# Running sums of a projection stage: triangular products replaced by transposes and VectorE scans, row statistics on ScalarE, one normalisation a group

## What was changed

In the running sums TensorE now only transposes w and w times v. VectorE forms the sums with scans along the tokens, four of 128 elements for each of the two, each starting from the last column of the group before. ScalarE no longer adds to kv; it now takes mean and variance of the rows of group g+8 (from tile 2 on) and makes the seeds of the reciprocal square roots, after which VectorE does one Newton step where it did three. VectorE normalises one group in each turn. At the start the projection weights come in three parts by columns, group 0 is loaded and normalised by itself, and two of the four modulation products that stood ahead of the projections are done among the first projections. In the last tile of the shared pass VectorE first multiplies the four accumulators by the gain into buffers, and adds them to the residual after the first routed work. The counts of the scatter-additions begin at one, since small loads of constants now use the same semaphores.

```diff
                 for m in range(NC):
                     at_ = slice(m * P, (m + 1) * P)
-                    ins = nc.tensor.matmul(bank_w[:, at_], w_t[g % 2][:, at_], tri_t[:, :], start=True, stop=True)
+                    ins = nc.tensor.transpose(bank_w[:, at_], w_t[g % 2][:, at_], ident_t[:, :])
...
                 for m in range(NC):
                     at_ = slice(m * P, (m + 1) * P)
-                    ins = nc.tensor.matmul(bank_kv[:, at_], kv_t[g % 2][:, at_], tri_t[:, :], start=True, stop=True)
+                    ins = nc.tensor.transpose(bank_kv[:, at_], kv_t[g % 2][:, at_], ident_t[:, :])
...
-            modulate(bank[2][:, :], 0, same_rows(1))
             pe.wait_ge(turn_in, 32)
             turn_group(0)
-            modulate(bank[7][:, :], 1, same_rows(1))
             for g in range(NG):
                 project(g, 0)
+                if g == 1:
+
+                    pe.wait_ge(gain_ok, 1)
+                    modulate(bank[0][:, :], 1, same_rows(1))
                 if 0 < g and g + 1 < NG:
                     turn_group(g + 1)
                 project(g, 1)
                 if g == 0:
...
-                    pe.wait_ge(ffn["s"].ev_ok, NSUB * LAST + j + 1)
+                    pe.wait_ge(left, j + 1)
                 for m in range(HC):
                     ins = nc.tensor.transpose(bank_g[j % 2][:, m * P:(m + 1) * P], gl_t[:, j % 2, m * P:(m + 1) * P],
...
+
+            def seed_spread(t, first=0, end=NSUB):
+
+                act.wait_ge(a.va_ok, t + 1 if (t, first) == (0, 0) else t + 2)
+                then(nc.scalar.activation(sv_a[:, 0, first:end], va_a[:, t % 2, first:end], ACT.Ln))
+                nc.scalar.activation(sv_a[:, 0, first:end], sv_a[:, 0, first:end], ACT.Exp, scale=-0.5).then_inc(a.sv_ok, 1)
+
+            def seed_root(t):
+                act.wait_ge(a.sq_ok, NSUB * (t + 1))
+                act.wait_ge(a.r_ok, t)
+                then(nc.scalar.activation(sv_a[:, 1, :], ss_a[:, t % 2, :], ACT.Ln, bias=eps_rms, scale=1.0 / D))
+                nc.scalar.activation(sv_a[:, 1, :], sv_a[:, 1, :], ACT.Exp, scale=-0.5).then_inc(a.ss_ok, 1)
...
 
-            def sum_kv(g):
-                act.wait_ge(a.cum, 3 * (g + 1))
-                act.wait_ge(a.sum_ok, g)
-                if g >= 2:
-                    act.wait_ge(a.y_ok, g - 1)
-                if g % G_SEQ == 0:
-                    ins = nc.scalar.activation(kv_sum[g % 2][:, :], bank[2][:, :], ACT.Copy)
-                else:
-                    for m in range(NC):
-                        at_ = slice(m * P, (m + 1) * P)
-                        ins = nc.scalar.activation(kv_sum[g % 2][:, at_], bank[2][:, at_], ACT.Identity,
-                                                   bias=kv_sum[(g - 1) % 2][:, (m + 1) * P - 1:(m + 1) * P])
-                ins.then_inc(a.sum_ok, 1)
+            def spread_of(g):
+
+                t, n = g // NSUB, g % NSUB
+                row, mean_, var_ = xr[:, g % (2 * NSUB), :], mv_a[:, t % 2, n, 0:1], mv_a[:, t % 2, n, 1:2]
+                act.wait_ge(xa_in, 16 * (g - 2 * NSUB + 3))
+
+                act.wait_ge(a.h_ok, NSUB * (t - 1))
+                act.wait_ge(a.mv_ok, g - 2 * NSUB)
+                then(nc.scalar.activation(junk_2[:, :], row, ACT.Copy, accum_out=sum_t[:, 0:1]))
+                then(nc.scalar.activation(mean_, sum_t[:, 0:1], ACT.Copy, scale=1.0 / D))
+                then(nc.scalar.activation(sum_t[:, 1:2], sum_t[:, 0:1], ACT.Copy, scale=-1.0 / (D * math.sqrt(D))))
+                nc.scalar.activation(junk_2[:, :], row, ACT.Square, scale=1.0 / math.sqrt(D), bias=sum_t[:, 1:2],
+                                     accum_out=var_).then_inc(a.mv_ok, 1)
 
             def reciprocal(g):
...
                 t, n = g // NSUB + 1, g % NSUB
-                if t < NT and n in (1, 2):
-                    square_h(NSUB * t + 2 * n - 2)
-                    square_h(NSUB * t + 2 * n - 1)
+                if g == 2:
+                    square_h(NSUB)
+                if 2 <= g < NG - NSUB + 1:
+                    square_h(g + NSUB - 1)
+                if g > 0 and n == 0:
+                    seed_root(g // NSUB)
+                    if t < NT:
+                        seed_spread(t)
                 square(g, 1)
                 seed(g)
                 exponential(g, 0, w_t)
                 exponential(g, 1, e_t)
+                if g == 0:
+                    seed_spread(1)
                 if g >= 1:
-                    sum_kv(g - 1)
                     reciprocal(g - 1)
+                if g + 2 * NSUB < NG:
...
                 [P, NC * NB_SEQ, P])).then_inc(c_silu, 1)
 
-            def rsqrt(dst, var, half, tmp_):
-
-                then(nc.vector.tensor_scalar(half, var.bitcast(I32), 1, None, ALU.logical_shift_right))
-                then(nc.vector.tensor_scalar(dst.bitcast(I32), half, -1.0, float(RSQRT_MAGIC), ALU.mult, ALU.add))
-                for _ in range(3):
-                    then(nc.vector.tensor_tensor(tmp_, dst, dst, ALU.mult))
-                    then(nc.vector.scalar_tensor_tensor(out=tmp_, in0=tmp_, scalar=-0.5, in1=var, op0=ALU.mult,
-                                                        op1=ALU.mult))
-                    then(nc.vector.scalar_tensor_tensor(out=dst, in0=tmp_, scalar=1.5, in1=dst, op0=ALU.add,
-                                                        op1=ALU.mult))
...
-                rsqrt(rs_a[:, t % 2, :], var_t[:, :], half_t[:, :], sqv[:, :])
+            def deviations(t, first=0, end=NSUB):
+                if t < 2:
+                    for n in range(first, end):
+                        ins = nc.vector.bn_aggr(mv_a[:, t % 2, n, :], stat_a[:, t % 2, n, :])
+                    then(ins)
+                else:
+
+                    dve.wait_ge(a.mv_ok, NSUB * (t - 1))
+                nc.vector.tensor_scalar(va_a[:, t % 2, first:end], mv_a[:, t % 2, first:end, 1], LN_EPS, None,
+                                        ALU.add).then_inc(a.va_ok, 1)
+
+            def one_step(dst, seed_, of):
+
+                step = sqv[:, 0:dst.shape[1]]
+                then(nc.vector.tensor_tensor(step, seed_, seed_, ALU.mult))
+                then(nc.vector.scalar_tensor_tensor(out=step, in0=step, scalar=-0.5, in1=of, op0=ALU.mult, op1=ALU.mult))
+                then(nc.vector.scalar_tensor_tensor(out=dst, in0=step, scalar=1.5, in1=seed_, op0=ALU.add, op1=ALU.mult))
+
+            def spread(t, first=0, end=NSUB):
+
+                dve.wait_ge(a.sv_ok, t + 1 if (t, first) == (0, 0) else t + 2)
+                dve.wait_ge(a.va_ok, t + 1 if (t, first) == (0, 0) else t + 2)
+                one_step(rs_a[:, t % 2, first:end], sv_a[:, 0, first:end], va_a[:, t % 2, first:end])
 
...
+                dve.wait_ge(a.ss_ok, t + 1)
+                one_step(rstd[:, :], sv_a[:, 1, :], var_t[:, :])
...
-                if g % G_SEQ == 0:
-                    then(nc.vector.tensor_scalar(W_t[g % 2][:, :], bank[0][:, :], W_EPS, None, ALU.add))
-                else:
-                    sum_before = in_chunks(W_t[(g - 1) % 2])[:, :, P - 1:P].broadcast_to([P, NC, P])
-                    then(nc.vector.tensor_tensor(in_chunks(W_t[g % 2]), in_chunks(bank[0]), sum_before, ALU.add))
+
+                for m in range(NC):
+                    at_ = slice(m * P, (m + 1) * P)
+                    from_ = W_EPS if g % G_SEQ == 0 else W_t[(g - 1) % 2][:, (m + 1) * P - 1:(m + 1) * P]
+                    ins = nc.vector.tensor_tensor_scan(W_t[g % 2][:, at_], bank[0][:, at_], tri_t[:, :], from_, ALU.add,
+                                                       ALU.bypass)
+                then(ins)
...
+            def sum_kv(g):
+                dve.wait_ge(a.cum, 3 * (g + 1))
+                dve.wait_ge(a.sum_ok, g)
+                if g >= 2:
+                    dve.wait_ge(a.y_ok, g - 1)
+                for m in range(NC):
+                    at_ = slice(m * P, (m + 1) * P)
+                    from_ = 0.0 if g % G_SEQ == 0 else kv_sum[(g - 1) % 2][:, (m + 1) * P - 1:(m + 1) * P]
+                    ins = nc.vector.tensor_tensor_scan(kv_sum[g % 2][:, at_], bank[2][:, at_], tri_t[:, :], from_, ALU.add,
+                                                       ALU.bypass)
+                ins.then_inc(a.sum_ok, 1)
...
-            for g in range(NG):
+            for g in range(1, NG):
                 t, n = g // NSUB + 1, g % NSUB
-                if g >= 1:
-                    k_times_v(g - 1)
+                k_times_v(g - 1)
                 if g >= 2:
                     quotient(g - 2)
                 if g == NG - 1:
                     split(0)
-
-                if t < NT:
-                    if n == 0:
-                        for m in range(0 if g == 0 else 2, NSUB):
-                            ins = statistics(NSUB * t + m)
-                        then(ins)
+                if n == 0:
+                    roots(g // NSUB)
+                    if t < NT:
                         deviations(t)
```

(166 more changed lines are left out.)

77 lines of the change are left out of this document (46 added, 31 removed).

## What the kernel has to compute

```python
h = _layernorm(x, axis=-1) * (1 + ca) + sa
qkv = _rms(h) @ w_qkv.T
q, k, v = jnp.split(qkv, 3, axis=-1)
q = _rms(q)
k = _rms(k)
w = jnp.exp(k)
kv_cum = jnp.cumsum(w * v, axis=1)
w_cum = jnp.cumsum(w, axis=1)
y = jax.nn.sigmoid(q) * (kv_cum / (w_cum + 1e-06))
uv = y @ w_swiglu.T
u, g = jnp.split(uv, 2, axis=-1)
x = x + ga * (h + u * jax.nn.silu(g) @ w_out.T)
...
h = _layernorm(x, axis=-1) * (1 + cb) + sb
x = x + gb * (routed + shared)
```

## Where the time went without the edit

| | before |
|---|---|
| median of 3 runs | 2011.24 us (2011.04 to 2012.4) |
| the profiled execution's own time | 2010.7 us |
| its span | 2008.9 us, mean granted clock 0.987 |
| TensorE busy in 260 to 300 us | 39.39 of 40 us |
| VectorE busy in 260 to 300 us | 31.20 of 40 us |
| ScalarE busy in 260 to 300 us | 21.68 of 40 us |
| VectorE busy over the span | 1279.0 us (64%) |

### One profiled run, no edit

One profiled execution on the slowest core, in us unless ns is written; L12 is line 12 of the kernel. 1 busy time (PEld: TensorE's weight loads), 2 busy tenths in 40 slices (PEclk: granted clock), 3 DMA queues, 4 the chain that ended last, 5 costly groups with the idle time before them and its releaser, 6 DMA issues.

```text
span 2008.9 us, 26671 instructions
## 1 busy us (share of the span) xinstructions
PE 1944.8 (97%) x9106; PEld 1567.2 (78%) x9106; DVE 1279.0 (64%) x2674; ACT 646.6 (32%) x1318; POOL 438.7 (22%) x315
## 2 busy tenths in 40 slices
PE   6999999999999999998999999999999999999996
PEld 4677888888888888886887787777787667688885
DVE  6577777685545555559164465466367686488886
ACT  3545556631111112111112212212223223255553
POOL 0012000040000000017000110110052252458887
PEclk8999999999999999999999999999999999999998
DMA  5124110141011210123111311311235464468888
GB/s 224 58 89 132 51 53 27 48 142 63 24 39 63 74 44 20 63 79 121 65 63 63 107 47 67 123 65 53 96 106 179 130 199 154 146 117 152 154 154 130
DMA packets 86112, 189.99 MB, mean 95 GB/s; under 512 B 10021, under 2 KB 26662, under 8 KB 80940
## 3 DMA queue, kind: packets, MB, share of 16 engines
q1 hardware_dynamic: 63116, 130.98, 19.3%
q0 software_dynamic: 22864, 57.31, 13.8%
HBM read 118.56 MB, written 72.12 MB: 95 GB/s over the span
## 4 chain that ended last, share of the span: by engine, by line
PE 75%; DVE 14%; issue 4%; ACT 4%; DMA 2%; SPq 0%; POOLq 0%; ACTq 0%; DVEq 0%
PE bank L670 11%; PE bank L672 11%; PE bank L671 11%; PE bank L675 8%; PE bank L677 8%; PE bank L676 8%; PE bank L909 3%; PE bank L911 2%; PE bank L896 1%; PE bank L939 1%; PE bank L937 1%; PE bank L938 1%; PE bank L836 1%; PE bank L689 1%; ACT kv_sum L1084 1%
## 5 line engine op out<-in xcount | busy, mean ns | idle before, releaser
L670 PE MATMUL bank<-x_hi,w_blk 128*128 128x512 f32 x1024 | 404.0, 395 | 9.2 <-DVE x_lo L1315 6.3
L672 PE MATMUL bank<-x_hi,w_blk 128*128 128x512 f32 x1024 | 399.9, 390 | 0.0
L671 PE MATMUL bank<-x_lo,w_blk 128*128 128x512 f32 x1024 | 399.4, 390 | 0.0
L1473 DVE TENSOR_TENSOR s_t<-act_t,bank 128x512 f32<-128x512 f32 x128 | 87.8, 686 | 302.9 <-PE bank L672 300.1
L670 PEld LDWEIGHTS bank<-x_hi,w_blk 128*128 128x128 f32 x1024 | 192.9, 188 | 50.1 <-DVE x_lo L1315 7.0
L1134 ACT ACTIVATE s_hi<-s_t 128x512 fp32r<-128x512 f32 x128 | 80.9, 632 | 458.8 <-DVE s_t L1473 436.4
L672 PEld LDWEIGHTS bank<-x_hi,w_blk 128*128 128x128 f32 x1024 | 192.8, 188 | 41.0
L671 PEld LDWEIGHTS bank<-x_lo,w_blk 128*128 128x128 f32 x1024 | 192.9, 188 | 38.8
L547 POOL TENSOR_SCALAR w_blk<-raw 128x1536 fp32r<-128x1536 f32 x16 | 23.8, 1487 | 854.3 <-PE bank L677 694.2
L675 PE MATMUL bank<-w_blk,s_hi 128*128 128x512 f32 x512 | 200.6, 392 | 0.0
L677 PE MATMUL bank<-w_blk,s_lo 128*128 128x512 f32 x512 | 199.3, 389 | 0.0
(11 more groups left out here) (250 smaller groups left out, 3635.8 us busy)
## 6 DMA issues: line engine op xcount, KB each, us to landing
x_t<-y_scratch SPq DMA_DIRECT2D x24, 1024.0 KB
residual<-r_t SPq DMA_DIRECT2D x16, 1024.0 KB, 4.3
r_t<-residual SPq DMA_DIRECT2D x16, 1024.0 KB
raw<-w_swi POOLq DMA_DIRECT2D x12, 768.0 KB, 4.5
y_scratch<-y_t SPq DMA_DIRECT2D x32, 256.0 KB, 2.7
r_t<-x_tok SPq DMA_DIRECT2D x8, 1024.0 KB
h_rows<-hrow SPq DMA_DIRECT2D x32, 256.0 KB
y_scratch<-hT SPq DMA_DIRECT2D x8, 1024.0 KB, 3.9
```

Source lines behind the costliest of these rows:

```text
L670: nc.tensor.matmul(dst, w[:, 0, col:col + P], rhs_hi, start=start, stop=False)
L671: nc.tensor.matmul(dst, w[:, 0, col:col + P], rhs_lo, start=False, stop=False)
L672: return nc.tensor.matmul(dst, w[:, 1, col:col + P], rhs_hi, start=False, stop=stop)
L1473: nc.vector.tensor_tensor(s_t[:, s % 2, :], act_t[:, s % 2, :], bank[4 + (2 * s + 1) % 3][:, :], ALU.mult).then_inc(f.s_ok, 1)
```

## Timing with the edit

Faster: a run takes 1.8% less time than it did.

The changed kernel takes 1975.18 us (median of 4 runs, 1973.46 to 1978.14) beside 2011.14 us before: a ratio of 0.9823, 95% interval 0.9807 to 0.9838, or 36 us less.

What follows compares the result with a forecast made beforehand. The prediction took TensorE to nearly set the pace in the projection stage, with VectorE sometimes late. Savings of 28 (TensorE work), 10 (lateness), 3 (handover) and 1 (start) make 42 us, so 1969 us, range 1960 to 1986 us.

Steps and rivals of the forecast that it cites:

- Shorter TensorE work, 28 us: Projection stage: two products of 0.89 us become transposes of 0.44 us; at 10.03 us a group, 31 groups give back 28 us.
- VectorE keeps up in the steady groups: Projection stage: VectorE, with eight scans gained and other work lost, has 8.7 to 9.7 us a group, just under TensorE's 10.03.
- Lateness falls by 10 us: Projection stage: groups run about 0.15 us late behind VectorE instead of 0.46, which saves another 10 us.
- The handover to the routed slots, 3 us: TensorE stands 4.70 us there; four gain products without the additions ahead of it should save about 3 us.
- The start, 1 us: Start of the kernel: reordered, but two modulation products only move behind the first projections, a gain of 1 us.
- The routed slots stay: Routed slots, after the projection stage and the passes between: claimed to stay as they were, with no term in the sum.

## Afterwards

### Why the prediction was right in its total and wrong in its terms

The forecast was 1969 us, 1960 to 1986; measured were 1975.2 us, 6 us more. The main cause of the 36 us is the projection stage: TensorE's own work fell from 10.93 to 10.00 us a group of 128 tokens, and VectorE was rearranged so that it follows. The 30 groups between the first and the 31st running sums took 25.4 us less. What these groups take beyond TensorE's own work is called lateness below.

- **Shorter TensorE work, 28 us.** The size was right: 27.9 us over 30 groups. The prediction took it for a gain of its own, though, and it isn't one. With nothing but the transposes put into the kernel before, it gained 9.5 us; the changed kernel with the triangular products put back still gained 15.5 us; together they gave 36 us. Over the 30 groups the same three numbers are 7.4, 7.8 and 25.4 us. So 10 to 11 us come only when both are there: with the transposes alone, 20.5 of the 27.9 us went into new waits, and with the triangular products back, the rearranged VectorE could save no more than the 12.7 us of lateness that there were.
- **VectorE keeps up in the steady groups.** Right, from 206 us on: 10.00 us a group, not one late but for 0.2 us now and then. Its load was put at 8.7 to 9.7 us and measured 9.4. Four scans were put at 0.9 to 1.4 us and take 1.6. With the normalisations put back in pairs, ahead of the low parts of the columns as before, the changed kernel was 5.8 us slower; whether by the uneven load or by the place is not shown.
- **Lateness falls by 10 us.** This is the step that failed. The prediction put lateness at 0.46 us a group before and 0.15 after; in all it went from 12.7 to 15.2 us. It spread an average over all groups without asking when the lateness arose. GpSimd splits weights between 107 and 173 us, and VectorE operations on two SBUF tiles then take up to 3.9 us instead of 0.75 or less. Of the lateness after, 12.5 us lie between 123 and 206 us. With GpSimd's subtractions left out of the changed kernel the 30 groups took 10.8 us less, and the kernel 7.7 us less; what was left, 4.4 us, is the forecast 0.15 us a group. The kernel before was hit too: 8.6 of its 12.7 us lie in the two groups behind a subtraction that stretched a VectorE product from 0.69 us to 2.6 and 2.4; most of that seems to be GpSimd's share, though no run leaves its work out of the kernel before. The change did nothing about these subtractions and left less slack for them: VectorE had 2.3 us a group to spare (10.93 less 8.6 busy), now 0.6. With the triangular products put back, 10.93 us a group and the same VectorE work, lateness was 4.9 us.
- **The handover to the routed slots, 3 us.** Wrong: nothing. TensorE's stand of 4.7 us went, and one of 4.9 us came a few matmuls later, when the postponed residual additions, 0.68 us when alone, took 1.5 to 2.8 us under GpSimd's work on weights and held up the next slot's low parts. With the whole last shared tile finished first again, as before the change, the changed kernel took 1973.96 us, as good as the same.
- **The start, 1 us.** Too small: the first sums came 4.5 us sooner, TensorE's first projection at 18.3 us instead of 25.4. In five traces with the new start the first sums came at 46 to 47 us, in a sixth at 49.1, and in two with the old start at 51, so the gain is 4 to 5 us in most executions. No run takes the start apart, so which of its changes gave this stays open.
- **"The routed slots stay."** Wrong, and worth 6 us. That the counts of the scatter-additions begin at one looks like bookkeeping. But with it went a minimum: before, each count was raised to at least one finished addition. That made the first of these additions, which GpSimd issues, wait for the ones just before them, 7 us apart, and GpSimd, at 3.45 us a slot just as slow as TensorE, ran 14.5 us behind until the gathers ended, and 6.5 us at the last addition. With those waits put back, the changed kernel took 1981.58 us, 6.4 us more.

So of the terms of the sum, 10 us of lateness and 3 us of handover were forecast and did not come, and about 3.5 us of start and 6 us of tail came unforecast: 42 - 13 + 9.5 is 38.5, and less the 2.5 us by which lateness grew, 36, as measured. The total lay in the range partly by luck, because the misses cancelled.

### What to carry to other kernels

Taking work from the engine that sets the pace and giving it to the next one pays only while the next one keeps slack for its worst turn, not for its mean: here 0.6 us a group was enough until GpSimd subtracted for 3.5 us and held VectorE up. Before counting on slack, look in the trace for two-input VectorE operations that last many times their usual time, and at what GpSimd does just then. And follow a wait's count to its value in the first rounds: a minimum that forces a few early waits can be paid at the very end if its engine has no spare time in between.

### What the runs showed of the hardware

- A scan of 128 elements takes 0.46 us, started every 0.38 to 0.40 us, where ordinary operations take 0.16 us for 4 elements and 0.69 us for 512. If a scan has the same fixed part, that is an estimated 2.4 ns an element against 1.0. The Trainium skill, DVE: opcode table, instruction layouts, handler registers and perf-mode slots, "Datapath and trigger behaviour", says that this scan runs at half throughput; the trace agrees roughly, with 2.3 times the price by this estimate.
- Four scans from PSUM with one SBUF operand did not lengthen under GpSimd's subtraction (0.46 us), while a product of two SBUF tiles did (0.68 to 3.31 us). A VectorE operation on four elements lengthened as far as one on 512 (2.88 us).
- A stand of TensorE costs more than its length. In a wait on VectorE of about 4 us the granted clock went from 1.00 to 0.50, the lower of two levels, and stayed there for 6 us; 10.0 us of work took 12.65 us. Behind the stand of 4.9 us in the routed slots it was 0.50 again, from 1724 to 1730 us.
- Issued from GpSimd, a gather and a scatter-addition of 128 rows take 3.45 us a slot (1.25 and 1.59 us with 0.30 us before each), which is as long as TensorE's slot here.
